# Column projections laid out as 128 channels and 64 channels doubled, with the bias added where results leave PSUM

## The edit

The channels are laid out as 128 (slot 0) and 64 (slot 1). The 64 of slot 1 are duplicated to partitions 64 to 127 by four transfers, one for each chunk, which SyncE issues ahead of the k copies. In chunks 1 to 3 the duplicate rows carry the remainder of the split, so that five products are summed, not six. Chunk 0 uses half-height products, and the v product has zeros in the duplicate rows of its weights. Biases are added at the evictions, those of v with the attention's result; for the three residual sums on VectorE, GpSimd adds them beforehand. The schedule is reordered, and the second half of the heads comes first in pv and pot. The rows of evictions and operands of x1t and y2t change with the slots; lines of that kind are left out.

```diff
-        w_qk = sb("w_qk", [CH + 1, 2, 2 * C])
+        w_qk = sb("w_qk", [128, 2, 2 * C])
         table_split = ctx.enter_context(nc.sbuf_tensor("table_split", [128, 2 * 2 * 2 * C], F32R))
         act_split = ctx.enter_context(nc.sbuf_tensor("act_split", [128, 2 * 4 * 2 * C], F32R))
-        w_v = sb("w_v", [CH + 1, 2, C])
+        w_v = sb("w_v", [128, 2, C])
+        one = sb("one", [128, ONES])
...
-        w_hi, w_lo, x_split = cs["hi"][0:CH + 1], cs["lo"][0:CH + 1], cs["x"][0:CH + 1]
+        w_hi, w_lo, x_split = cs["hi"], cs["lo"], cs["x"]
...
-        SCHEDULE = [("qk", 0), ("qk", 1), ("v", 0), ("v", 1), ("s", 0), ("qk", 2), ("v", 2), ("pv", 0), ("s", 1),
-                    ("qk", 3), ("pot", 0), ("v", 3), ("s", 2), ("pv", 1), ("v", 4), ("v", 5), ("v", 6), ("s", 3),
+        SCHEDULE = [("qk", 0), ("v", 0), ("qk", 1), ("v", 1), ("v", 2), ("s", 0), ("qk", 2), ("s", 1), ("v", 3),
+                    ("pv", 0), ("qk", 3), ("pot", 0), ("s", 2), ("v", 4), ("pv", 1), ("v", 5), ("v", 6), ("s", 3),
                     ("pv", 2), ("v", 7), ("pot", 1), ("pv", 3), ("pot", 2), ("pot", 3)]
         SUMS_ON_DVE = (5, 6, 7)
+        SLOT = [slice(0, 128), slice(128, C)]
+        HALVES = (1, 0)
...
-            a, ct = divmod(n, 2)
-            y2 = cl["y2t"][0:CH, ct, :].rearrange("p (s a b l) -> p a s b l", s=S, a=NCH, b=4)[:, a]
-            turned = pb[ring_bank["pot", n]][0:CH, :].rearrange("p (l b s) -> p s b l", l=4, b=4)
-            xv = x1t[0:CH, ct, a * TOK:(a + 1) * TOK].rearrange("p (b l s) -> p s b l", b=4, l=4)
-            return y2, turned, xv
+            a, slot = n // 2, 1 - n % 2
+            rows = slice(0, SLOT[slot].stop - SLOT[slot].start)
+            y2 = cl["y2t"][rows, slot, :].rearrange("p (s a b l) -> p a s b l", s=S, a=NCH, b=4)[:, a]
+            turned = pb[ring_bank["pot", n]][rows, :].rearrange("p (l b s) -> p s b l", l=4, b=4)
+            xv = x1t[rows, slot, a * TOK:(a + 1) * TOK].rearrange("p (b l s) -> p s b l", b=4, l=4)
+            return y2, turned, xv, one[rows, ONE_V + slot:ONE_V + slot + 1]
...
-            load_with_bias("w_qk")
-            load_with_bias("w_v")
-            for name in LOADS[8:]:
+            for name in LOADS[6:]:
                 load(name)
+            sp.wait_ge(x1_act, NCH + 1)
+            sp.wait_ge(x1_dve, NCH - 1)
+            for a in range(NCH):
+                n = slice(a * TOK, (a + 1) * TOK)
+                sp.dma_start(x1t[64:128, 1, n], x1t[0:64, 1, n]).then_inc(ld_twice[a], 16)
...
-            pool.wait_ge(ld["w_qk"], 32)
+            pool.wait_ge(ld["w_qk"], 16)
             link(pool.tensor_copy(w_hi[:, :, :], w_qk[:, :, :]))
-            link(pool.tensor_tensor(w_lo[:, :, :], w_qk[:, :, :], w_hi[:, :, :], ALU.subtract))
+            link(pool.tensor_tensor(w_lo[:, 0, :], w_qk[:, 0, :], w_hi[:, 0, :], ALU.subtract))
+            link(pool.tensor_tensor(w_lo[0:64, 1, :], w_qk[0:64, 1, :], w_hi[0:64, 1, :], ALU.subtract))
+            link(pool.memset(w_lo[64:128, 1, :].bitcast(F32), 0.0))
...
-                for ct in range(2):
-                    k = slice(0, CH + 1 - ct)
-                    o = pool.tensor_tensor(x_split[k, 1, ct, :], x1t[k, ct, n], x_split[k, 0, ct, :], ALU.subtract)
-                    if ct == 0:
-                        link(o)
-                o.then_inc(x1_lo, 1)
+                link(pool.tensor_tensor(x_split[:, 1, 0, :], x1t[:, 0, n], x_split[:, 0, 0, :], ALU.subtract))
+                tail = x_split[64:128, 0, 1, :]
+                pool.tensor_tensor(tail, x1t[64:128, 1, n], tail, ALU.subtract).then_inc(x1_lo, 1)
                 pool.wait_ge(x1_lo, a)
+                if a == 2:
+                    for i, m in enumerate(SUMS_ON_DVE):
+                        y2, _, xv, bias = sum_parts(m)
+                        pool.tensor_scalar(y2, xv, bias, None, ALU.add).then_inc(x1_vb, 1)
+                        pool.wait_ge(x1_vb, i + 1)
...
+            pool.memset(cl["y2t"][64:128, 1, :], 0.0).then_inc(y2_zero, 1)
+            pool.wait_ge(y2_zero, 1)
...
-                for ct in range(2):
-                    k = slice(0, CH + 1 - ct)
-                    o = copy(x_split[k, 0, ct, :], x1t[k, ct, n])
-                o.then_inc(x1_hi, 1)
-            act.wait_ge(x1_ones, 1)
+                copy(x_split[:, 0, 0, :], x1t[:, 0, n])
+                act.wait_ge(ld_twice[a], 16)
+                copy(x_split[:, 0, 1, :], x1t[:, 1, n]).then_inc(x1_hi, 1)
...
-                        copy(dst[:, a % 2, :], pb[ring_bank["qk", 3 * a + j]][:, :]).then_inc(cq_act, 1)
+                        act.activation(dst[:, a % 2, :], pb[ring_bank["qk", 3 * a + j]][:, :], ACT.Identity,
+                                       bias=one[:, ONE_QK + 2 - j:ONE_QK + 3 - j]).then_inc(cq_act, 1)
...
-                            copy(y2, turned).then_inc(y2_act, 1)
+                            act.activation(y2, turned, ACT.Identity, bias=bias).then_inc(y2_act, 1)
...
-                        mm = pe.transpose(x1_bank(u // 2, ct)[0:CH, (t % 4) * 128:(t % 4 + 1) * 128],
-                                          x_nat[:, t, ct * CH:(ct + 1) * CH], ident[:, :])
+                        n = SLOT[ct].stop - SLOT[ct].start
+                        mm = pe.transpose(x1_bank(u // 2, ct)[0:n, (t % 4) * 128:(t % 4 + 1) * 128],
+                                          x_nat[:, t, SLOT[ct]], ident[:, :])
...
             pe.wait_ge(x1_act, NCH + 1)
-            pe.wait_ge(x1_ones, 1)
-            pe.wait_ge(ld["w_qk"], 32)
-            pe.wait_ge(ld["w_v"], 32)
+            pe.wait_ge(ld["w_qk"], 16)
+            pe.wait_ge(ld["w_v"], 16)
             for kind, a in SCHEDULE:
                 if kind == "qk":
                     n = slice(a * TOK, (a + 1) * TOK)
-                    if a >= 1:
-                        pe.wait_ge(x1_lo, a)
+                    if a == 0:
+                        def wide(j):
+                            w0 = 128 * (2 - j)
+                            pe.matmul(pb[ring_bank["qk", j]][:, :], w_qk[:, 0, w0:w0 + 128], x1t[:, 0, n],
+                                      start=True, stop=False)
+                        def narrow(j, half):
+                            w0, k = 128 * (2 - j), slice(64 * half, 64 * half + 64)
+                            pe.matmul(pb[ring_bank["qk", j]][:, :], w_qk[k, 1, w0:w0 + 128], x1t[k, 1, n],
+                                      start=False, stop=True).then_inc(cq_mm, 1)
+                        wide(0)
+                        pe.wait_ge(x1_dve, NCH - 1)
+                        narrow(0, 0)
+                        wide(1)
+                        wide(2)
+                        narrow(1, 0)
+                        pe.wait_ge(ld_twice[0], 16)
+                        narrow(2, 1)
+                        continue
+                    pe.wait_ge(x1_lo, a)
                     for j in range(3):
                         ring_free("qk", 3 * a + j)
-                        w0 = 128 * (2 - j)
-                        if a >= 1:
-                            parts = [(w, i, ct) for w, i in ((w_lo, 0), (w_hi, 1), (w_hi, 0)) for ct in range(2)]
-                            for k, (w, i, ct) in enumerate(parts):
-                                mm = pe.matmul(pb[ring_bank["qk", 3 * a + j]][:, :], w[0:CH + 1 - ct, ct, w0:w0 + 128],
-                                               x_split[0:CH + 1 - ct, i, ct, :], start=(k == 0), stop=(k == 5))
-                            mm.then_inc(cq_mm, 1)
-                            continue
-                        for ct in range(2):
-                            if (j, ct) == (0, 1):
-                                pe.wait_ge(x1_dve, NCH - 1)
-                            kk = CH + 1 - ct
-                            mm = pe.matmul(pb[ring_bank["qk", 3 * a + j]][:, :], w_qk[0:kk, ct, w0:w0 + 128],
-                                           x1t[0:kk, ct, n], start=(ct == 0), stop=(ct == 1))
+                        w = slice(128 * (2 - j), 128 * (3 - j))
+                        parts = [(w_lo[:, 0, w], x_split[:, 0, 0, :]), (w_lo[:, 1, w], x_split[:, 0, 1, :]),
+                                 (w_hi[:, 0, w], x_split[:, 1, 0, :]), (w_hi[:, 0, w], x_split[:, 0, 0, :]),
+                                 (w_hi[:, 1, w], x_split[:, 0, 1, :])]
+                        for k, (weights, x) in enumerate(parts):
+                            mm = pe.matmul(pb[ring_bank["qk", 3 * a + j]][:, :], weights, x, start=(k == 0), stop=(k == 4))
                         mm.then_inc(cq_mm, 1)
                 if kind == "v":
                     ring_free("v", a)
+                    pe.wait_ge(ld_twice[a // 2], 16)
                     for i in range(2):
                         t = 2 * a + i
-                        for ct in range(2):
-                            kk = CH + 1 - ct
+                        for slot in range(2):
                             mm = pe.matmul(pb[ring_bank["v", a]][:, i * C:(i + 1) * C],
```

(107 more changed lines are left out.)

## What the kernel has to compute

```python
B, S, L, D = x.shape                       # 1, 32, 64, 192; 12 heads of 16
def qkv(inp, w, b):
    p = inp @ w.T + b
    q, k, v = jnp.split(p, 3, axis=-1)
    rs = lambda t: t.reshape(B, S, L, H, dh)
    return (rs(q), rs(k), rs(v))
...
out = _layer_norm(x + row_out, g1, beta1)
q, k, v = qkv(out, w_col, b_col)
col_attn = jnp.einsum('bilhc,bjlhc->bhijl', q, k)
col_attn = jax.nn.softmax(col_attn, axis=-2)
col_out = jnp.einsum('bhijl,bjlhd->bilhd', col_attn, v).reshape(B, S, L, D)
out = _layer_norm(out + col_out, g2, beta2)
```

## The kernel as it stood

| what | value |
|---|---|
| time, median of 3 runs (lowest, highest) | 161.69 us (161.34, 162.93) |
| the profiled execution's own time | 161.94 us |
| its span in the profile | 160.2 us |
| TensorE matmul busy | 144.6 us (90%) |
| VectorE busy | 96.1 us (60%) |
| GpSimd busy | 90.2 us (56%) |
| ScalarE busy | 76.6 us (48%) |
| chain that ended last: TensorE, VectorE, ScalarE, GpSimd, DMA | 64%, 14%, 5%, 5%, 4% |

### Its profile

One profiled execution on the slowest core, in us unless ns is written; L12 is line 12 of the kernel. 1 busy time (PEld: TensorE's weight loads), 2 busy tenths in 40 slices (PEclk: granted clock), 3 DMA queues, 4 the chain that ended last, 5 costly groups with the idle time before them and its releaser, 6 DMA issues.

```text
span 160.2 us, 3860 instructions
## 1 busy us (share of the span) xinstructions
PE 144.6 (90%) x1556; PEld 104.4 (65%) x1556; DVE 96.1 (60%) x253; ACT 76.6 (48%) x151; POOL 90.2 (56%) x84
## 2 busy tenths in 40 slices
PE   6899999999797779999999999965789999999892
PEld 2472225388795435877868798854688889578760
DVE  1000646246589850029398298989798936864883
ACT  3023231104329953595936849781199823543600
POOL 8999944888534879560140930019879999500000
PEclk9999999999999999999999999999999999999999
DMA  5999860000000001222121220000000000000047
GB/s 132 306 360 322 205 162 31 1 4 0 0 0 2 2 0 29 49 57 52 45 45 33 49 45 14 4 0 4 0 2 4 0 0 0 0 4 0 0 150 243
DMA packets 9519, 9.44 MB, mean 59 GB/s; under 512 B 2071, under 2 KB 7373, under 8 KB 9502
## 3 DMA queue, kind: packets, MB, share of 16 engines
q1 hardware_dynamic: 8814, 7.86, 17.5%
q10 hardware_dynamic: 688, 1.34, 2.7%
HBM read 6.05 MB, written 1.57 MB: 48 GB/s over the span
## 4 chain that ended last, share of the span: by engine, by line
PE 64%; DVE 14%; ACT 5%; POOL 5%; DMA 4%; issue 3%; SPq 1%; POOLq 0%; DVEq 0%
PE bank L878 7%; PE bank L754 7%; PE bank L919 5%; PE bank L721 5%; PE bank L896 4%; PE bank L980 4%; PE bank L764 4%; PE bank L784 4%; PE bank L886 3%; PE bank L1090 3%; DMA arena<-x_t_dram 3%; PE bank L726 3%; PE bank L1010 3%; PE bank L1040 2%; PE bank L998 2%
## 5 line engine op out<-in xcount | busy, mean ns | idle before, releaser
L525 ACT ACTIVATE vx<-bank 32x384 f32<-32x384 f32 (+4 forms) x43 | 20.2, 479 | 11.3 <-PE bank L721 9.5
L1132 DVE TENSOR_SCALAR arena<-bank,row_bias,parity 128x512 f32<-128x512 f32 x12 | 9.2, 806 | 22.1 <-PE bank L764 16.8
L1232 DVE TENSOR_REDUCE w_row_v<-bank 128x12 f32<-128x384 f32 x16 | 8.8, 550 | 16.8 <-PE bank L919 16.8
L486 POOL TENSOR_TENSOR arena<-arena,x1t 96x512 f32<-96x512 f32 x5 | 7.7, 1548 | 14.0 <-ACT arena L525 13.6
L461 POOL TENSOR_TENSOR act_split<-x1t,act_split 97x512 fp32r<-97x512 f32 (+1 forms) x6 | 7.6, 1270 | 11.1 <-ACT act_split L525 10.8
L878 PE MATMUL bank<-act_split,table_split 97*128 97x512 f32 (+1 forms) x54 | 13.7, 406 | 0.0
L525 ACT ACTIVATE arena<-bank 128x512 f32<-128x512 f32 (+1 forms) x17 | 9.6, 595 | 6.3 <-PE bank L878 2.8
L919 PE MATMUL bank<-kx,arena 128*32 128x256 f32 (+1 forms) x256 | 11.9, 328 | 0.6 <-DMA kx<-arena 0.4
L878 PEld LDWEIGHTS bank<-act_split,table_split 97*128 97x128 f32 (+1 forms) x54 | 10.1, 190 | 3.0 <-issue 0.6
L896 PE MATMUL bank<-w_v,x1t 97*128 97x192 f32 (+1 forms) x64 | 11.5, 329 | 0.0
L754 PE MATMUL bank<-arena,w_row_qk 128*32 128x512 f32 x96 | 11.1, 596 | 0.0
(11 more groups left out here) (131 smaller groups left out, 328.1 us busy)
## 6 DMA issues: line engine op xcount, KB each, us to landing
x_nat<-x_nat_dram SPq DMA_DIRECT2D x4, 384.0 KB, 8.1
kx<-arena SPq DMA_DIRECT2D x48, 32.0 KB, 1.9
out_dram<-arena SPq DMA_DIRECT2D x8, 192.0 KB, 2.0
arena<-x_t_dram ACTq DMA_DIRECT2D x2, 512.0 KB, 7.1
arena<-x_t_dram SPq DMA_DIRECT2D x2, 512.0 KB, 8.5
w_row_qk<-w_row_qk_dram ACTq DMA_DIRECT2D x1, 288.0 KB, 6.7
w_qk<-w_qk_dram SPq DMA_DIRECT2D x1, 288.0 KB
mix_in<-mix_in_dram SPq DMA_DIRECT2D x1, 224.0 KB, 12.2
```

The source lines that it names most:

```text
L486: pool.tensor_tensor(y2, y2, xv, ALU.add).then_inc(y2_pool, 1)
L525: return act.activation(o, i, ACT.Copy)
L1132: o = dve.tensor_scalar(r["k"][:, p, par, :], pb[(2 * p + 1) % 6][:, :], row_bias[:, PAIRS + p:PAIRS + p + 1], parity[:, par:par + 1], ALU ...
L1232: dve.tensor_reduce(cmax[:, t, :], sc, AX.X, ALU.max).then_inc(cmax_dve, 1)
```

## Measured

About level: a run takes 0.45% more time than it did.

| what | before | after |
|---|---|---|
| time, median of 20 runs (lowest, highest) | 162.12 us (160.87, 162.93) | 162.93 us (161.67, 165.65) |
| ratio to the kernel before, 95% interval | | 1.0045 (1.0024 to 1.0067) |
| the profiled execution's own time / its span | 161.94 / 160.2 us | 162.59 / 160.8 us |

What follows compares the result with a forecast made beforehand. TensorE was taken as busy without a gap, the first scores released by k copies; 1.0 us late, pv 0 in hand, less 0.73 and 1.3, gave about +0.5: 161.69 plus about 0.4 to 0.6, 162.1 us, range 159.8 to 164.0.

Steps and rivals of the forecast that it cites:

- Five passes instead of six save 0.73 us a chunk: q/k products of chunks 1 to 3: one of six passes removed, 0.73 us of TensorE a chunk, 2.2 us in three.
- Two half-height products side by side save 0.9 us in chunk 0: First chunk's twelve passes (5.43 us) may lose about 0.9 us, as two half-height products stand on different rows.
- The queue moves by 2.7 us: ScalarE's second copy of leading bits waits for a duplicate, so first eviction and all k copies move by 2.7 us.
- The landing of the duplicate: Duplicating transfer ahead of the k copies: two issues at 0.68 us and a landing of 1.95 from about 58.45 give 61.8.
- The second scores are released near 80.8, 1.0 us late: Second scores' k copies land near 80.8 us (before about 78); TensorE is then 1.0 us late, pv 0 still to do.
- the landing of their k copies: k copies for the second scores: forecast to land near 80.8 us, before about 78.
- VectorE, no longer dividing before its second scores, gives back 1.3 us: VectorE no longer divides pv 0's result ahead of its second scores: an estimated 1.3 us less on TensorE's path.
- The order of the steps: Second scores now come before pv 0 (1.4 us); before, they stood behind v chunk 2 (1.31 us) and probabilities-times-v.
- The strongest way to slower, duplicates landing in 3.5 us,: Duplicates, 128 KB each, land in 3.5 us, all later k copies slip as much again: 163.6 us; slower had chance 0.32.

## Review

### Why the prediction was right in the whole, and which terms were off

Forecast were 162.1 us, hardly slower, with most of what the passes save used up by a later queue of k copies. The measured ratio is 1.0045 (1.0024 to 1.0067). The main cause is as forecast: the channels of the second slot are now duplicated by transfers; ScalarE waits for one of them (2.41 us) before its first eviction, SyncE's twelve copies of k per chunk start 1.9 us later by the clock (62.22 against 60.30 us), and TensorE waits for them before the first and the second scores. With that one eviction moved ahead of the wait and nothing else changed, the changed kernel took 161.79 us, ratio 0.9966 (0.9927 to 1.0005), and its column stage, from the first product to the fourth scores, took 39.6 us instead of 41.8. The same transfers and the wait put into the kernel before made that stage 2.0 us longer, and the kernel 2.5% slower (1.0178 to 1.0318). The new order of the steps hides part of this delay, so that only 0.9 us of the stage is left.

The ledger of that stretch, by starts on TensorE (40.93 us before, 41.81 after):

| part | change, us |
|---|---|
| q/k products of chunks 0 and 1 and v products of chunk 0 | -0.65 |
| q/k products of chunks 2 and 3 (4.30 to 3.70 and 3.55 each) | -1.35 |
| waits (0.36 + 0.22 before; 0.61 + 1.45 + 0.83 after) | +2.31 |
| later v, scores, pv and transposes, each between 0.02 shorter and 0.19 longer | +0.57 |

Point by point:

- **Five passes instead of six save 0.73 us a chunk, and not all of it counts.** The size held about: 0.60 and 0.75 in chunks 2 and 3. That they would not all count held too. Put back as pure time into the changed kernel, nine passes (2.2 us) cost 1.2 us; with the eviction moved they cost 1.9. Taken out of the kernel before alone, they brought 1.0 us of the stage.
- **Two half-height products side by side save 0.9 us in chunk 0.** This term was mis-sized, and has the wrong sign: the chunk lost 0.26 us. The pair does run as one, in 1.10 us, but each change between full-height and half-height products costs something: from the first product to the second it is 1.05 us, where it was 0.86 in the kernel before. From the first product to the next step chunk 0 went from 4.86 to 5.12 us. It did not reach the forecast of the time, because time saved ahead of the first scores only lengthens TensorE's wait for the k copies.
- **The queue moves by 2.7 us.** It moved by 2.4 from the first product (2.71 to 5.14). The landing of the duplicate was put at 1.95 us and was 2.38. But the forecast counted two whole issues of 0.68 us ahead of it, and the landing runs from the start of the second, 0.58 us after the first (57.96 and 58.54).
- **The second scores are released near 80.8, 1.0 us late.** Wrong: they started at 79.63, 22.55 us after the first product against 22.67 before, no later at all. Some 0.5 us of the error is a misread row: the 0.89 us from 78.88 on hold 48 of the 96 matmuls of pv 0, so that pv 0 (the probabilities of chunk 0 times v) did not end at 79.8, and the second scores of the kernel before began at 80.26. The other 0.7 us is the landing of their k copies, which was put too late.
- **VectorE, no longer dividing before its second scores, gives back 1.3 us.** This step failed. From the start of the second scores to the next step it is 2.91 us instead of 3.14 us, which had a wait of 0.22 us for VectorE inside: a gain of 0.2, as there was no more to give back. These last two errors, 1.1 us each (a lateness of 1.0 us that was none, a gain of 1.3 us that was 0.2), had opposite signs, so the sum came out near the truth partly by luck: from the second to the fourth scores 0.75 us was saved in chunk 3, and pv 0 (1.56 us) was moved in behind the second scores.
- **The order of the steps.** It was treated as a shift of work from one side of the wait to the other. It was worth more: with the old order put back into the changed kernel the time was 164.68 us (ratio 1.0167, 1.0111 to 1.0222), and the stage took 43.2 us instead of 41.8.
- **The strongest way to slower, duplicates landing in 3.5 us,** did not come about: the profile has 2.3 us as their median landing.

What stays open: the transfers in the kernel before cost 4.0 us by the timed runs but 2.0 us in the column stage of the trace. And the 0.57 us of small lengthenings were not isolated.

### What to carry to other kernels

A saving on the busiest engine pays only where that engine is not about to wait: find what releases its next steps, here a queue of transfers that an eviction starts, before counting the saved work. What the last of these transfers releases, and how long before its need it lands, is to be read again after each change: for the fourth scores it was 1.0 us before and is 0.1 us now. When a new transfer is waited for in the middle of an engine's ordered work, look at what stands behind that wait and does not need the transfer; moving one such instruction ahead of it was worth 0.8% here (1.0045 to 0.9966) and turned a small loss into what may be a small gain. And a new order of steps is to be judged with the delay it must hide, for the same order that looks like a mere shuffle was worth 1.4 us of the stage.

### What the runs showed of the hardware

**A queue that issues one transfer after another is a resource of its own.** Each 32 KB copy of k takes SyncE 0.59 us to issue at the median, 0.04 us lies between two, and now and then one takes 1.3 to 1.9 us. From the start of the twelve copies to the first scores it is 9.9 us, for 384 KB. The chain of the kernel after shows them one by one:

```profile
57.96 0.54 SPq L361
...
58.54 2.38 DMA x1t<-x1t
...
62.78 0.04 issue
62.83 0.59 SPq L374
...
64.09 1.38 SPq L374
...
69.94 2.05 DMA kx<-arena
```

The four times larger duplicate (64 rows instead of 16) needed 2.38 us from the start of its issue to its landing where a k copy needed 2.05, so four times the bytes cost 0.33 us here. The Trainium skill, "DMA: Bandwidth & Descriptors", section "Anatomy of one DMA — SWDGE (gpsimd) path", gives a transfer issued by GpSimd a fixed part of about 2.0 us. No run here issues one from GpSimd; SyncE's two kinds come out near it, at 2.05 and 2.38 us.

**Half-height products side by side, and the price of changing height.** The weight loads of the kernel after in chunk 0:

```profile
58.13 0.29 PEld L888 LDWEIGHTS bank<-x1t,w_qk 64*128 64x128 f32 x2 [0.76 <-DVE x1t L1235]
...
59.18 0.30 PEld L883 LDWEIGHTS bank<-x1t,w_qk 128*128 128x128 f32 x2 [0.76 <-issue]
...
60.15 0.19 PEld L883 LDWEIGHTS bank<-x1t,w_qk 128*128 128x128 f32 x1 [0.24 <-issue]
61.10 0.30 PEld L888 LDWEIGHTS bank<-x1t,w_qk 64*128 64x128 f32 x4 [0.76 <-issue]
```

Between products of one height the next weights are loaded after 0.24 us, while the array still works. At each change of height the load waits 0.76 us. (The first row names VectorE, but VectorE's last work on x1t ended at 57.88, 0.25 us earlier.) The last line's four loads belong to two float32 products on different row halves; they took 1.10 us together, and one such product alone took 1.06. The Trainium skill, "TensorEngine Tiling (Array Packing)", section "Key Properties", says that changing the tiling mode drains TensorE; the trace agrees, with 0.76 against 0.24 us.

**The same sum on VectorE became a third shorter by another operand.** The groups of the column stage, before and after:

```profile
L1224 DVE TENSOR_TENSOR arena<-bank,x1t 96x512 f32<-96x512 f32 x3 | 2.9, 1035 | 0.0
...
L1249 DVE TENSOR_TENSOR arena<-bank,arena 128x512 f32<-128x512 f32 x2 | 1.4, 682 | 0.0
```

The three residual sums took 1.04 us each when they read x1t across its columns, and 0.68 us when they read the residual that GpSimd had laid into the output's place beforehand (0.67 for the one on 64 rows, so the number of rows is not the reason). It bought nothing: GpSimd's own sums end later than VectorE's (112.60 against 111.70 us), and preparing the operand took GpSimd 6.3 us in three instructions off the path.
